# Keys spread over the heads by DMA, three moves handed to VectorE and a third softmax sum to GpSimd, in a transformer block on Trainium2

## The chip, the cores and the metric

The kernel runs on the 8 cores of one Trainium2 chip. Each core takes 4 of the 32 sequences ("tiles" of 128 tokens by 256 features) and shares nothing with the others. Each core has five engines with an in-order instruction stream each: TensorE (PE in the rows, PEld for its weight loads), VectorE (DVE), ScalarE (ACT), GpSimd (POOL) and SyncE (SP), which here only issues DMAs. They meet at semaphores. The metric is device time of the slowest core, in microseconds (us).

## The reference, cut to what matters

```python
# A: gated cross attention, 16 heads of 16 features, keys and values from ctx
q, k, v = split_heads(layernorm(x) @ Wq.T + bq), split_heads(ctx @ Wk.T + bk), split_heads(ctx @ Wv.T + bv)
scores = einsum('bhqd,bhkd->bhqk', q, k) / sqrt(16);  scores = where(mask, -1e9, scores)
x = x + tanh(g_xattn) * ((softmax(scores) @ v) @ Wo.T + bo)
# B: causal attention with rope on y = layernorm(x), then a mixture of experts
y = layernorm(x)
q, k, v = rope(y) @ Wq.T + bq, rope(y) @ Wk.T + bk, y @ Wv.T + bv
u = layer_norm(y + (softmax(causal(q k / sqrt(16))) @ v) @ out_proj.T + out_bias, ln1)
gates = softmax(u @ gate_w.T + gate_b);  the 2 best of 8 experts, each u @ expert_w[e].T + expert_b[e]
x = x + tanh(g_ffn) * layer_norm(u + sum of the 2 gated experts, ln2)
```

## The kernel before

A core works through eight attention phases, A for the cross attention and B for the causal one, in the order A0, A1, A2, B0, A3, B1, B2, B3 (the digit is the tile), and then through the experts, four pairs of experts for each tile. Every engine's stream is an order written out by hand in code, one call a line, so the order in which an engine meets its work is fixed when the kernel is written; each call waits on semaphores for its inputs. PSUM has eight banks: four hold the scores of one phase (4 heads to a bank), and four are "work banks", handed from use to use by the table `WORK_USES`; `FREED_BY` says which semaphore tells that a use's bank is free.

A phase goes as follows. TensorE writes the mask into the four score banks (`seed`) once the exponentials of the phase before have read them, then multiplies queries and keys (`scores`, 24 matmuls). Heads are 16 features wide but a matmul here takes strips of 32, two heads: so the keys are laid out twice, once with the features of the even heads kept and the odd ones zero, and once the other way, and each goes in as a high and a low part (`k_hi`, `k_lo`, 128x512 each). VectorE takes the row maxima of each bank (`maxima`, L931), ScalarE the exponentials (`exponentials`, 16 of 128x128), TensorE transposes the probabilities bank by bank (`transpose_probs`), ScalarE copies each bank to SBUF (`probs_copy`), TensorE multiplies with the values (`attend`). The softmax sums of banks 0 and 1 are made on GpSimd, by halving twice (`sum_quarters`, L1315 and L1317) with a last sum on VectorE (`inverse_sums`, L938); those of banks 2 and 3 come from ScalarE's accumulator, which adds an instruction to each exponential. Reciprocals are spread and transposed (`inverse_rows`, `inverse_t`, `inverse_copy`), VectorE divides (`divide`), TensorE projects, VectorE adds the residual (`finish_a`, `finish_b`) and takes the statistics for the next norm. GpSimd then adds epsilon (L1206), takes the inverse root (`inverse_root`, L1208) and normalises (`normalise`, L1212). For B it also does two of the three steps of the rope (`rope_odd` L1296, `rope_sum` L1302).

The keys take three steps: VectorE adds the bias, multiplies by the head mask and so writes the doubled form from PSUM (`keys`, L926, two instructions of 128x256); ScalarE rounds it (`keys_high`, `k_hi`, 128x512); GpSimd subtracts (`keys_low`, `k_lo`, L1307, 128x512). SyncE issues all loads (but three) in one list, with a single wait in it, ahead of the expert bias.

The experts are `expert_pair` on TensorE (six matmuls of 128x512) and `expert_sum` on VectorE (L1015), eight a tile, each adding to the one before.

## Time and profile before

| | |
|---|---|
| median of 3 runs | 124.82 us (124.69 to 125.31) |
| the profiled execution | 124.75 us |
| its span on core 0, the slowest | 123.0 us |
| spans of all cores | 121.9 to 123.0 us |
| TensorE busy | 106.5 us (87 %) |
| VectorE busy | 87.9 us (71 %) |
| ScalarE busy | 79.5 us (65 %) |
| GpSimd busy | 88.1 us (72 %) |
| granted TensorE clock, core 0 | 0.987 of full |

Busy is the time in which at least one instruction of the engine was under way; idle is the rest. TensorE's matmuls overlap, so that a new one can begin before the last has ended, and a small pause may not show at all. The span is from first to last instruction; the execution is 1.75 us longer than it.

### The profile page before, as it was taken

The numbers are of one execution on the slowest core, as the hardware profiler recorded it, in microseconds if no ns is written. First come the engines' busy times: TensorE is split into PE (matmuls) and PEld (weight loads), VectorE is DVE, ScalarE is ACT, GpSimd is POOL, SyncE is SP. The second block draws the span as 40 slices with busy tenths as digits, with TensorE's granted clock in tenths as the row PEclk, the third lists the DMA queues.
The fourth block names the chain that finished last, engine by engine and source line by source line (L and its number), as shares of the span: only waits on it lengthen the run. The fifth ranks groups of instructions, "written<-read, shape, count | busy, mean of one in ns | idle before, by whom it ended". The sixth has DMA issues, their size and how long they took to land.

```text
span 123.0 us, 3162 instructions; the slowest of 8 cores (121.9 to 123.0 us)
## 1 busy us (share of the span) xinstructions
PE 106.5 (87%) x1086; PEld 81.7 (66%) x1086; DVE 87.9 (71%) x233; ACT 79.5 (65%) x295; POOL 88.1 (72%) x148
## 2 busy tenths in 40 slices
PE   7978995899659989997989989999999999999700
PEld 2546993787449757785769758867867787778500
DVE  6135995365456685857596779958998998998863
ACT  2132898799929999899999979999983200120000
POOL 6357998999799899999999799999994802031020
PEclk9999999999999999999999999999999999999995
DMA  3799999992000000000000000000000010001101
GB/s 100 189 250 280 225 217 255 339 312 93 0 11 0 0 0 5 0 0 3 5 0 0 5 0 0 0 5 0 0 5 5 0 38 5 0 0 48 43 0 43
DMA packets 4207, 7.63 MB, mean 62 GB/s; under 512 B 728, under 2 KB 2400, under 8 KB 3936
## 3 DMA queue, kind: packets, MB, share of 16 engines
q1 hardware_dynamic: 3760, 7.23, 21.1%
q10 hardware_dynamic: 432, 0.20, 0.7%
q8 instruction: 9, 0.15, 0.5%
q14 instruction: 6, 0.05, 0.1%
HBM read 6.91 MB, written 0.52 MB: 60 GB/s over the span
## 4 chain that ended last, share of the span: by engine, by line
POOL 38%; DVE 23%; PE 15%; issue 10%; DMA 6%; ACT 3%; SPq 2%; POOLq 1%; DVEq 0%
DVE scratch L1015 11%; POOL normed L1212 7%; PE bank L287 6%; DMA x_in<-in_x 6%; POOL inv_sums L1315 5%; POOL k_lo L1307 4%; POOL scratch L1296 3%; POOL scratch L1317 3%; POOL base L1281 2%; PE bank L294 2%; ACT probs L683 2%; PE bank L411 2%; POOL inv_sums L1323 2%; POOL rstd_B L1208 2%; PE bank L299 2%
## 5 line engine op out<-in xcount | busy, mean ns | idle before, releaser
L693 ACT ACTIVATE probs_t<-bank 128x512 f32<-128x512 f32 x32 | 19.9, 671 | 2.4 <-PE bank L411 2.4
L683 ACT ACTIVATE probs<-bank,neg_max_A 128x128 f32<-128x128 f32 x64 | 20.6, 422 | 0.4 <-DVE neg_max_A L931 0.3
L683 ACT ACTIVATE probs<-bank,neg_max_B 128x128 f32<-128x128 f32 x64 | 20.6, 413 | 0.2 <-DVE neg_max_B L931 0.2
L411 PE MATMUL bank<-ident,probs 128*128 128x128 f32 x128 | 19.1, 278 | 1.0 <-ACT probs L683 0.6
L411 PEld LDWEIGHTS bank<-ident,probs 128*128 128x128 f32 x128 | 14.1, 140 | 4.5 <-issue 2.6
L1015 DVE SCALAR_TENSOR_TENSOR scratch<-bank,gates,scratch 128x256 f32<-128x256 f32 x32 | 15.3, 479 | 2.0 <-issue 0.3
L294 PE MATMUL bank<-w_experts_hi,u_hi 128*128 128x512 f32 x32 | 14.1, 439 | 0.1
L931 DVE TENSOR_REDUCE neg_max_B<-bank 128x4 f32<-128x512 f32 x16 | 10.3, 680 | 4.3 <-PE bank L402 4.3
L294 PE MATMUL bank<-w_experts_hi,u_lo 128*128 128x512 f32 x32 | 12.7, 396 | 0.0
L294 PE MATMUL bank<-w_experts_lo,u_hi 128*128 128x512 f32 x32 | 12.6, 395 | 0.0
L1315 POOL TENSOR_TENSOR inv_sums<-probs 128x256 f32<-128x256 f32 x16 | 11.8, 739 | 0.6
L931 DVE TENSOR_REDUCE neg_max_A<-bank 128x4 f32<-128x512 f32 x16 | 10.2, 679 | 1.3 <-PE bank L402 1.3
L1206 POOL TENSOR_SCALAR var_eps<-mean_var 128x1 f32<-128x1 f32 x8 | 1.5, 192 | 13.2 <-DVE mean_var L856 12.9
L1307 POOL TENSOR_TENSOR k_lo<-scratch,k_hi 128x512 fp32r<-128x512 f32 x8 | 10.4, 1294 | 0.4 <-ACT k_hi L672 0.2
L1265 POOL TENSOR_TENSOR w_experts_lo<-w_experts_f,w_experts_hi 128x512 fp32r<-128x512 f32 x8 | 10.2, 1285 | 0.1
L926 DVE SCALAR_TENSOR_TENSOR scratch<-bank,cols,head_mask 128x256 f32<-128x256 f32 x16 | 7.0, 476 | 4.6 <-POOL head_mask L1224 2.9
L430 PE MATMUL bank<-probs_t,values 128*32 128x128 f32 x256 | 10.1, 278 | 0.0
L683 ACT ACTIVATION_READ_ACCUMULATOR probs<-bank,neg_max_A 128x1 f32 x32 | 8.9, 279 | 0.0
L683 ACT ACTIVATION_READ_ACCUMULATOR probs<-bank,neg_max_B 128x1 f32 x32 | 8.8, 275 | 0.0
L1317 POOL TENSOR_TENSOR scratch<-inv_sums 128x128 f32<-128x128 f32 x16 | 7.5, 468 | 1.3
L430 PEld LDWEIGHTS bank<-probs_t,values 128*32 128x32 f32 x256 | 6.1, 109 | 2.5 <-issue 1.9
L672 ACT ACTIVATE k_hi<-scratch 128x512 fp32r<-128x512 f32 x8 | 5.6, 697 | 2.8 <-DVE scratch L926 2.8
(125 smaller groups left out, 270.3 us busy)
## 6 DMA issues: line engine op xcount, KB each, us to landing
w_experts_f<-in_experts SPq DMA_DIRECT2D x2, 1024.0 KB, 16.0
rows_B<-in_rows_B SPq DMA_DIRECT2D x1, 772.0 KB, 12.1
x_in<-in_x SPq DMA_DIRECT2D x4, 128.0 KB, 7.2
out<-x_in SPq DMA_DIRECT2D x4, 128.0 KB, 1.7
ctx_t<-in_ctxT SPq DMA_DIRECT2D x3, 128.0 KB, 7.4
rows_A<-in_rows_A SPq DMA_DIRECT2D x1, 257.0 KB, 7.6
w_Ak<-in_Ak SPq DMA_DIRECT2D x1, 256.0 KB, 3.2
w_Aq<-in_Aq SPq DMA_DIRECT2D x1, 256.0 KB, 6.6
```

Of the source, the lines that this page charges most:

```text
L294: done = pe.matmul(out_ap, l, r, start=n == 0, stop=n == len(terms) - 1)
L411: done = pe.transpose(bank[:, i * P:(i + 1) * P], probs[prob_slot(tag, t)][:, b * GROUP + i, :], ident[:])
L430: done = pe.matmul(bank[strip:strip + STRIP, c * P:(c + 1) * P], values[t][:, head_of(b, i), :], probs_t[prob_slot(tag, t)][:, b * GROUP + ...
L683: done = act.activation(probs[prob_slot(tag, t)][:, n, :], score_banks[b][:, i * P:(i + 1) * P], ACT.Exp, bias=neg_max[tag][t][:, n:n + 1] ...
L693: act.activation(probs_t[prob_slot(tag, t)][:, b * GROUP:(b + 1) * GROUP, :].rearrange("p h q -> p (h q)"), work_bank(f"{tag}_pt{b}", t)[: ...
L931: dve.tensor_reduce(neg_max[tag][t][:, b * GROUP:(b + 1) * GROUP], score_banks[b][:].rearrange("p (h k) -> p h k", k=P), AXIS_X, ALU.max, ...
L1015: dve.scalar_tensor_tensor(out=moe[t][e % 2], in0=work_bank(f"pair{e // 2}", t)[:, (e % 2) * EMBED:(e % 2 + 1) * EMBED], scalar=gates[t][: ...
L1212: pool.tensor_scalar(normed[t][:], src[t][:], mean_var[n][t][:, 0:1], rstd[n][t][:], ALU.subtract, ALU.mult).then_inc(sem[signal], 1)
L1265: pool.tensor_tensor(experts_lo[:, :, cut], experts_f[stage][:, :, at * EMBED:(at + 1) * EMBED], experts_hi[:, :, cut].bitcast(F32), ALU.s ...
L1307: pool.tensor_tensor(k_lo[t][:], k_heads[t], k_hi[t][:].bitcast(F32), ALU.subtract).then_inc(sem[tag + "_kl"], 1)
L1315: pool.tensor_tensor(half_sums[t], exps[:, :, 0:P // 2], exps[:, :, P // 2:P], ALU.add).then_inc(sem[tag + "_half"], 1)
L1317: pool.tensor_tensor(quarter_sums[t][:, b * GROUP:(b + 1) * GROUP, :], half_sums[t][:, :, 0:P // 4], half_sums[t][:, :, P // 4:P // 2], AL ...
```

## The change

The keys of all phases but A0 are no longer doubled by an engine. ScalarE now reads the keys from PSUM with the bias added and rounded (`keys_high`, two instructions of 128x128, like the queries), VectorE subtracts (`keys_low`, two of 128x128), and SyncE copies the even and odd partitions into a zeroed `k_masked` with two DMAs of 128 KB from SBUF to SBUF (`spread_keys`). For this the features of a pair of heads are interleaved, and the scale moves into the copies. VectorE zeroes `k_masked` of tiles 1 to 3 at the start. A0 keeps the three old steps, under new names.

Three moves go to VectorE: the copy of bank 3 of the transposed probabilities (from ScalarE), the normalisation for A and B, and the addition of epsilon (both from GpSimd). GpSimd sums three banks and ScalarE's accumulator one. The orders of all engines and the table of work banks are written anew. The core of the diff, with the new functions:

```diff
-POOL_SUMS = 2
+POOL_SUMS = 3
-COPIED_BY = ("act", "act", "act", "act")
+COPIED_BY = ("act", "act", "act", "dve")
-    ("A_k", 0, 0), ("A_x_t", 0, 1), ("A_q", 0, 2), ("A_k", 1, 3), ("A_k", 2, 0),
+    ("A_k", 0, 0), ("A_x_t", 0, 1), ("A_q", 0, 2), ("A_k", 1, 3), ("A_v", 0, 0),
-        k_hi, k_lo = (per_tile(f"k_{part}", [P, CHUNKS, 2, P], F32R) for part in ("hi", "lo"))
+        k_masked = per_tile("k_masked", [P, 2, 2, CHUNKS, P], F32R)
+        k_hi, k_lo = ([a[:, :, part] for a in k_masked] for part in range(2))
+        keys = [a[:].bitcast(F32R).rearrange("p (part c k) -> p part c k", part=2, c=CHUNKS) for a in scratch]
...
+            def spread_keys(tag, t):
+
+                sp.wait_ge(sem[tag + "_kl"], CHUNKS * (t + (tag == "B")))
+                if tag == "A":
+                    sp.wait_ge(sem["c_masked"], t)
+                for odd in range(2):
+                    sp.dma_start(k_masked[t][odd:P:2, odd].bitcast(F32), keys[t][odd:P:2].bitcast(F32)).then_inc(sem[f"{tag}_km{t}"], 16)
...
-                if c == 0:
-                    pe.wait_ge(sem[tag + "_kh"], t + 1)
-                    pe.wait_ge(sem[tag + "_kl"], t + 1)
+                if c == 0 and (tag, t) == ("A", 0):
+                    pe.wait_ge(sem["first_kl"], 1)
+                elif c == 0:
+                    pe.wait_ge(sem[f"{tag}_km{t}"], 32)
...
             def keys_high(tag, t):
-                act.wait_ge(sem[tag + "_kf"], CHUNKS * (t + 1))
-                act.activation(k_hi[t][:], k_heads[t], ACT.Copy).then_inc(sem[tag + "_kh"], 1)
+                act.wait_ge(sem[tag + "_k_mm"], t + 1)
+                if t == 0:
+                    act.wait_ge(sem["c_cols"], 2)
+                for c in range(CHUNKS):
+                    act.activation(keys[t][:, 0, c, :], work_bank(tag + "_k", t)[:, c * P:(c + 1) * P], ACT.Identity,
+                                   bias=k_col[tag][:, c:c + 1]).then_inc(sem[tag + "_kh"], 1)
...
+                dve.wait_ge(sem["mv_" + n], t + 1)
+                dve.tensor_scalar(var_eps[n][t][:], mean_var[n][t][:, 1:2], EPS, None, ALU.add).then_inc(sem["ve_" + n], 1)
...
+            def normalise(n, src, signal, t):
+                dve.wait_ge(sem["rs_" + n], t + 1)
+                dve.tensor_scalar(normed[t][:], src[t][:], mean_var[n][t][:, 0:1], rstd[n][t][:], ALU.subtract,
+                                   ALU.mult).then_inc(sem[signal], 1)
...
+            def keys_low(tag, t):
+
+                dve.wait_ge(sem[tag + "_kh"], CHUNKS * (t + (tag == "B")))
+                for c in range(CHUNKS):
+                    dve.scalar_tensor_tensor(out=keys[t][:, 1, c, :], in0=work_bank(tag + "_k", t)[:, c * P:(c + 1) * P],
+                                             scalar=k_col[tag][:, c:c + 1], in1=keys[t][:, 0, c, :].bitcast(F32), op0=ALU.add,
+                                             op1=ALU.subtract).then_inc(sem[tag + "_kl"], 1)
...
+            def zero_masked(t):
+                dve.memset(k_masked[t][:].bitcast(F32), 0.0).then_inc(sem["c_masked"], 1)
...
-            def keys_low(tag, t):
-
-                pool.wait_ge(sem[tag + "_kh"], t + 1)
-                pool.tensor_tensor(k_lo[t][:], k_heads[t], k_hi[t][:].bitcast(F32), ALU.subtract).then_inc(sem[tag + "_kl"], 1)
```

The new orders at three places. First GpSimd, before: from the low keys of tile 2 to the rope sum of tile 0 (a digit at the end of a name is the tile; `inv_sums<-probs` and `scratch<-inv_sums` are the two halvings of one bank, `x10` is the residual of tile 0).

```order
L1307 TENSOR_TENSOR k_lo2<-scratch2,k_hi2 128x512
L1315 TENSOR_TENSOR inv_sums1<-probs1 128x256
L1317 TENSOR_TENSOR scratch1<-inv_sums1 128x128
L1315 TENSOR_TENSOR inv_sums1<-probs1 128x256
L1317 TENSOR_TENSOR scratch1<-inv_sums1 128x128
L1281 TENSOR_TENSOR base1<-x_in,rows_A 128x256
L1206 TENSOR_SCALAR var_eps_B0<-mean_var_B0 128x1
L1208 TENSOR_TENSOR rstd_B0<-var_eps_B0,neg_half 128x1
L1323 TENSOR_SCALAR inv_sums1<-inv_heads_A1 128x256
L1212 TENSOR_SCALAR normed0<-x10,mean_var_B0,rstd_B0 128x256
L1296 TENSOR_TENSOR scratch0<-normed0,rope 128x128 x2
L1302 TENSOR_TENSOR scratch0<-scratch0 128x256
```

And now, from the first sum of A1 to the same rope sum:

```order
L1382 TENSOR_TENSOR inv_sums1<-probs1 128x256
L1384 TENSOR_TENSOR scratch1<-inv_sums1 128x128
L1279 TENSOR_TENSOR rstd_A3<-var_eps_A3,neg_half 128x1
L1382 TENSOR_TENSOR inv_sums1<-probs1 128x256
L1384 TENSOR_TENSOR scratch1<-inv_sums1 128x128
L1382 TENSOR_TENSOR inv_sums1<-probs1 128x256
L1384 TENSOR_TENSOR scratch1<-inv_sums1 128x128
L1279 TENSOR_TENSOR rstd_B0<-var_eps_B0,neg_half 128x1
L1368 TENSOR_TENSOR scratch0<-normed0,rope 128x128 x2
L1374 TENSOR_TENSOR scratch0<-scratch0 128x256
```

The low keys, the normalisation, the base and the epsilon are gone from ahead of the rope sum, the spreading of the reciprocals stands behind it, and a third pair of halvings is in. Second VectorE between the residual of tile 0 and the maxima of A2, before (`values` are the values with their bias, `neg_max_A2<-bank0` is the first maximum of A2):

```order
L964 SCALAR_TENSOR_TENSOR x10<-bank7,tanh_gains,base0 128x256
L854 BN_STATS stats_B0<-x10 128x6
L856 BN_AGGR mean_var_B0<-stats_B0 128x2
L938 TENSOR_REDUCE sums_A1<-scratch1 128x8
L942 RECIPROCAL inv_heads_A1<-sums_A1 128x16
L931 TENSOR_REDUCE neg_max_A2<-bank0 128x4
```

And now:

```order
L1013 SCALAR_TENSOR_TENSOR x10<-bank5,tanh_gains,base0 128x256
L883 BN_STATS stats_B0<-x10 128x6
L885 BN_AGGR mean_var_B0<-stats_B0 128x2
L887 TENSOR_SCALAR var_eps_B0<-mean_var_B0 128x1
L903 TENSOR_SCALAR normed3<-x_in,mean_var_A3,rstd_A3 128x256
L987 TENSOR_REDUCE sums_A1<-scratch1 128x12
L991 RECIPROCAL inv_heads_A1<-sums_A1 128x16
L903 TENSOR_SCALAR normed0<-x10,mean_var_B0,rstd_B0 128x256
L980 TENSOR_REDUCE neg_max_A2<-bank0 128x4
```

Epsilon and two normalisations now stand ahead of the first maximum of A2. Third SyncE, before: from the load of `w_Bq` to the first store.

```order
L224 DMA w_Bq<-in_Bq 128x512
L235 DMA rows_B<-in_rows_B 128x1544
L224 DMA w_Bv<-in_Bv 128x512
L224 DMA w_Bo<-in_Bo 128x512
L263 DMA gate_f<-in_gate_w 128x16
L265 DMA expert_bias<-in_expert_b 8x256 [waits s_c_gates]
L238 DMA w_experts_f<-in_experts 128x2048 x2
L242 DMA out<-x_in 128x256 [waits s_out] x4
```

And now, to the spreading of the keys of B0 (another pair, of A1, stands ahead of the rope's load, and three more behind):

```order
L236 DMA w_Bq<-in_Bq 128x512
L258 DMA k_masked<-scratch 64x512 [waits s_c_masked,s_A_kl]
L258 DMA k_masked<-scratch 64x512
L247 DMA rows_B<-in_rows_B 128x1544
L236 DMA w_Bv<-in_Bv 128x512
L236 DMA w_Bo<-in_Bo 128x512
L285 DMA gate_f<-in_gate_w 128x16
L250 DMA w_experts_f<-in_experts 128x2048 x2
L258 DMA k_masked<-scratch 64x512 [waits s_c_masked,s_A_kl]
L258 DMA k_masked<-scratch 64x512
L258 DMA k_masked<-scratch 64x512 [waits s_B_kl]
L258 DMA k_masked<-scratch 64x512
```

The loads behind `w_Bq` wait for the low keys of A2, and the keys of A3 and B0 are issued behind 2 MB of experts.

## Rows read from the trace of the kernel before

**Rows 1.** The page's first line.

```profile
span 123.0 us, 3162 instructions; the slowest of 8 cores (121.9 to 123.0 us)
```

**Rows 2.** Busy time in three stretches cut at the scores of B0 and B3.

```profile
12.50:41.70 29.20, 24.71 (x300) 20.12 (x296) 18.77 (x47) 25.14 (x101) 26.41 (x40) 1.00 0.54 151
41.70:81.80 40.10, 37.54 (x483) 29.03 (x484) 30.03 (x76) 38.23 (x145) 37.22 (x59) 1.00 0.01 2
81.80:123.00 41.20, 33.82 (x223) 26.55 (x223) 33.68 (x96) 13.11 (x47) 17.10 (x29) 0.96 0.04 14
```

In rows 2 the columns are the stretch, its length, then busy us (and instructions) of PE, PEld, DVE, ACT, POOL, then the granted clock, the DMA share and GB/s.

**Rows 3.** The chain that ended last: start, length, what.

```profile
32.18 1.23 POOL normed L1212
...
40.31 1.27 POOL k_lo L1307
```

**Rows 4.** TensorE's timeline: start, length, instruction, idle before.

```profile
11.55 0.39 PE L402 MATMUL bank<-k_hi,q_hi 32*128 32x256 f32 x4
...
35.78 0.44 PE L299 MATMUL bank<-ident,scratch 128*128 128x128 f32 x2 [1.45 <-POOL scratch L1302]
...
115.56 0.40 PE L294 MATMUL bank<-w_experts_lo,u_hi 128*128 128x512 f32 x1
115.80 0.39 PE L294 MATMUL bank<-w_experts_hi,u_lo 128*128 128x512 f32 x1
```

**Rows 5.** ScalarE's timeline.

```profile
22.64 1.14 ACT L683 ACTIVATE probs<-bank,neg_max_A 128x128 f32<-128x128 f32 x4
...
37.14 0.38 ACT L683 ACTIVATE probs<-bank,neg_max_A 128x128 f32<-128x128 f32 x1
...
37.48 0.39 ACT L683 ACTIVATE probs<-bank,neg_max_A 128x128 f32<-128x128 f32 x1
...
59.12 1.09 ACT L693 ACTIVATE probs_t<-bank 128x512 f32<-128x512 f32 x2
```

**Rows 6.** Groups of instructions: count, busy, mean ns of one.

```profile
L1315 POOL TENSOR_TENSOR inv_sums<-probs 128x256 f32<-128x256 f32 x16 | 11.8, 739 | 0.6
L1307 POOL TENSOR_TENSOR k_lo<-scratch,k_hi 128x512 fp32r<-128x512 f32 x8 | 10.4, 1294 | 0.4 <-ACT k_hi L672 0.2
L931 DVE TENSOR_REDUCE neg_max_B<-bank 128x4 f32<-128x512 f32 x16 | 10.3, 680 | 4.3 <-PE bank L402 4.3
L1317 POOL TENSOR_TENSOR scratch<-inv_sums 128x128 f32<-128x128 f32 x16 | 7.5, 468 | 1.3
L926 DVE SCALAR_TENSOR_TENSOR scratch<-bank,cols,head_mask 128x256 f32<-128x256 f32 x16 | 7.0, 476 | 4.6 <-POOL head_mask L1224 2.9 <-PE bank L287 1.8
L1212 POOL TENSOR_SCALAR normed<-x,mean_var_B,rstd_B 128x256 f32<-128x256 f32 x4 | 4.9, 1228 | 0.2
L915 DVE SCALAR_TENSOR_TENSOR q_lo<-bank,cols,q_hi 128x128 fp32r<-128x128 f32 x16 | 4.7, 334 | 0.2 <-ACT q_hi L667 0.2
L1030 DVE MEMSET values<- 128x512 f32 x4 | 1.9, 485 | 1.1 <-PEq L1498 1.0
```

**Rows 7.** VectorE's timeline.

```profile
10.43 0.43 DVE L854 BATCH_NORM_STATS2 stats_A<-x_in 128x6 f32<-128x256 f32 x1 [1.87 <-DMA x_in<-in_x]
...
33.50 0.43 DVE L898 TENSOR_TENSOR scratch<-normed,rope 128x256 f32<-128x256 f32 x1 [1.54 <-POOL normed L1212]
...
54.78 0.95 DVE L898 TENSOR_TENSOR scratch<-normed,rope 128x256 f32<-128x256 f32 x1
...
115.45 2.83 DVE L1015 SCALAR_TENSOR_TENSOR scratch<-bank,gates,scratch 128x256 f32<-128x256 f32 x5
...
118.78 0.18 DVE L856 BATCH_NORM_AGGREGATE mean_var<-stats 128x2 f32<-128x6 f32 x1
119.91 0.48 DVE L886 SCALAR_TENSOR_TENSOR normed<-scratch,mean_var,rows_B 128x256 f32<-128x256 f32 x1 [0.95 <-POOL rstd L1208]
```

**Rows 8.** DMA issues: size of one, median us from issue to landing.

```profile
w_experts_f<-in_experts SPq DMA_DIRECT2D x2, 1024.0 KB, 16.0
...
out<-x_in SPq DMA_DIRECT2D x4, 128.0 KB, 1.7
```

More of the change, by code:

```diff
@@ L27 @@
 SCALE = HEAD_DIM ** -0.5
+ROOT_SCALE = SCALE ** 0.5
 EPS = 1e-5
@@ L85, with freed_by @@
         FREED_BY[f"{_tag}_pt{_b}"] = (f"{_tag}_pt_{_engine}", COPIES[_engine], COPIED_BY[:_b + 1].count(_engine))
+def freed_by(use, t):
+    if (use, t) == ("A_k", 0):
+        return "first_kf", CHUNKS
+    name, each, place = FREED_BY[use]
+    return name, each * t + place
 SIGNALS = (
@@ L278, in take_work @@
                     if WORK_USES[n][2] == bank:
-                        name, each, place = FREED_BY[WORK_USES[n][0]]
-                        pe.wait_ge(sem[name], each * WORK_USES[n][1] + place)
+                        name, count = freed_by(*WORK_USES[n][0:2])
+                        pe.wait_ge(sem[name], count)
                         break
@@ L780, in scalar_program @@
+            y_copy(1)
+            queries("B", 1)
+            inverse_copy("A", 2)
+            exponentials("A", 3, 0)
+            keys_high("B", 1)
+            exponentials("A", 3, 1)
+            probs_copy("B", 0, 1)
+            exponentials("A", 3, 2)
+            probs_copy("A", 3, 0)
+            exponentials("A", 3, 3)
+            probs_copy("A", 3, 1)
+            probs_copy("A", 3, 2)
             probs_copy("B", 0, 2)
-            probs_copy("B", 0, 3)
-            exponentials("A", 3, 0)
@@ L799, in scalar_program @@
-            inverse_copy("A", 3)
-            keys_high("B", 2)
-            exponentials("B", 1, 2)
-            queries("B", 2)
+            y_copy(2)
+            exponentials("B", 1, 0)
+            inverse_copy("A", 3)
+            exponentials("B", 1, 1)
+            exponentials("B", 1, 2)
+            rope_copy(2)
             exponentials("B", 1, 3)
             probs_copy("B", 1, 0)
+            keys_high("B", 2)
+            queries("B", 2)
+            expert_high(3)
             u_high(0)
@@ L1091, in vector_program @@
-            maxima("A", 3, 3)
-            finish_b(0)
-            add_values("B", 1)
-            stats_u(0)
+            finish_a(2)
+            keys_low("B", 1)
+            maxima("A", 3, 3)
+            queries_low("B", 1)
+            add_values("B", 1)
+            stats_y(2)
+            probs_copy("B", 0, 3)
+            inverse_sums("B", 0)
+            inverse_sums("A", 3)
+            apply_y(2)
+            rope_even(2)
             maxima("B", 1, 0)
             maxima("B", 1, 1)
-            inverse_sums("A", 3)
+            probs_copy("A", 3, 3)
@@ L1098, in vector_program @@
+            divide("B", 0)
             maxima("B", 1, 2)
-            keys("B", 2)
-            apply_u(0)
             divide("A", 3)
             maxima("B", 1, 3)
+            finish_b(0)
+            stats_u(0)
+            finish_a(3)
+            stats_y(3)
+            apply_u(0)
+            keys_low("B", 2)
+            apply_y(3)
+            queries_low("B", 2)
             add_values("B", 2)
-            finish_a(3)
-            queries_low("B", 2)
-            stats_y(3)
+            u_low(0)
@@ L1417, in gpsimd_program @@
             expert_low(7)
+            residual(0)
+            base_b(3)
             inverse_root("1", 2)
@@ L1467 @@
     mask = a["mask_Bx1xSxS2_bk1"][:, 0]
-    by_head = np.concatenate([np.arange(h * HEAD_DIM, (h + 1) * HEAD_DIM) for h in HEAD_ORDER])
+    by_head = np.concatenate([np.stack([HEAD_DIM * h + np.arange(HEAD_DIM) for h in HEAD_ORDER[n:n + 2]], axis=1).reshape(-1)
+                              for n in range(0, HEADS, 2)])
     in_proj, in_bias = a["L0_ffn_in_proj_w"], a["L0_ffn_in_proj_b"]
```

608 lines of the change are left out of this document (301 added, 307 removed), and 3 rows, old and new, of the table WORK_USES.

## The prediction

> **What bounds the kernel now.** I read the busy times by stretch first, then the chain of waits, then the timelines of single engines. Cut at the scores of B0 and of B3, the span falls into three stages after a head of 12.5 us [rows 2]. In stage 1 (29.2 us: A0, A1, A2) the reader is to see that no engine is full: GpSimd 26.4, ScalarE 25.1, TensorE 24.7, VectorE 18.8. In stage 2 (40.1 us: B0, A3, B1, B2) three are: ScalarE 38.2, TensorE 37.5, GpSimd 37.2, and VectorE, at 30.0, is the one with room. In stage 3 (41.2 us: B3, the experts) TensorE and VectorE are busy for 33.8 and 33.7, the other two for less than half, and TensorE has its last matmul at 115.8 [rows 4] with VectorE five sums behind it [rows 7].
>
> The chain of waits says which of the engines of stage 1 sets its length: GpSimd. It runs through the normalisation of B0 at 32.18 and the low keys of B0 at 40.31 [rows 3], and the largest pause of TensorE, 1.45 us at 35.78, is for the rope sum of tile 0, which GpSimd makes [rows 4].
>
> **The change, stage by stage.** The prices first. An exponential costs ScalarE 0.25 us: four take 1.14, one is 0.38 long, so three steps are 0.76; with the accumulator the step is 0.34, from 37.14 to 37.48 [rows 5]. So 0.09 is saved for each of the 32 that lose it, not the length of the accumulator's instruction, which overlaps. Two bank copies on ScalarE take 1.09 [rows 5], one about 0.5; on VectorE a copy of the same bank isn't shown. The nearest row is the maximum over a whole bank, 0.68 [rows 6], the other bound 0.5; I take 0.65, since the maximum too reads 128x512 from PSUM. Low keys cost GpSimd 1.29, a normalisation 1.23, the halvings of one bank 0.74 + 0.47 = 1.21 [rows 6]. A normalisation on VectorE is not shown: it lies between its smallest instruction, 0.18, and a two-input one of the same size, 0.48 [rows 7]; I take 0.4, nearer the second, which is also 256 wide. Epsilon is one of the smallest, 0.2. The new low keys are two instructions like those of the queries, 0.33 each, in place of two of 0.48 [rows 6], so 0.28 less a phase. The last sum goes from 256 to 384 elements; 128 more are 0.14 by the same two rows. ScalarE's key step stays at two short for one long, and I put nothing for it.
>
> *Head.* VectorE zeroes three tiles of 128x1024, 1.0 us each by 0.485 for half of one [rows 6], while it waits for x. Without that cover they cost up to 1 us on the first normalisation. The low queries of A0 no longer stand behind the statistics that waited for x of tile 1 until 10.43 [rows 7], so the first scores, at 11.55 [rows 4], can come a little earlier. Net 0.2 us gained.
>
> *Stage 1.* GpSimd loses four low keys (5.2), four normalisations (4.9) and five epsilons (1.0) and gains three third banks (3.6): 26.4 becomes 18.9. ScalarE loses 12 accumulators (1.1) and two copies (1.0): 23.0. VectorE takes four normalisations (1.6), five epsilons (1.0), two copies (1.3) and 0.4 for wider sums, and gives back 1.1 on the keys: 22.0. TensorE stays at 24.7 and is now the fullest. It can give at most 29.2 - 24.7 = 4.5, at least nothing. I take 3.8, because the engine that held it falls by 7.5, and no other rises to TensorE's load; the rest stays as pauses.
>
> *Stage 2.* ScalarE loses 16 accumulators (1.4) and four copies (2.0), but two roundings of expert weights move in ahead of B3 (1.0): 35.8. GpSimd loses three low keys (3.9), three normalisations (3.7) and five epsilons (1.0), gains four third banks (4.8) and two low parts of experts, as long as low keys (2.6): 36.0. VectorE gets four copies (2.6), three normalisations (1.2), five epsilons (1.0), 0.6 of sums and two expert sums (0.57 each by five in 2.83 [rows 7], so 1.1), and gives back 0.8 on the keys and 0.4 with a value step that moves behind B3: 30.0 becomes 35.3. TensorE gets an expert pair ahead of B3, six matmuls 0.24 apart [rows 4], 1.4, and stands at 38.9. The four engines are levelled, none emptied: between 0 and 1.2 us can be gained, and I take 0.6. What is late next is VectorE's turn: behind each bank copy stand the remaining maxima of the next phase, for which ScalarE waits.
>
> *Stage 3.* VectorE gets two copies (1.3), the value step (0.4), six epsilons (1.1) and 0.1 of sums, and is rid of two expert sums (1.1): 1.8 more. At the end it stood 0.95 us waiting for the root of tile 3 [rows 7]; now the last step of tile 2, two instructions of 0.48, stands in that place, which takes the 0.95 off. Net 0.9 lost, if VectorE stays the last.
>
> The sum against the profiled execution (124.75 us: its span of 123.0 [rows 1] and 1.75 around it): 124.75 - 0.2 - 3.8 - 0.6 + 0.9 = 121.05, so 121.0. The median of the runs, 124.82, is 0.07 above that execution, too little to count.
>
> **The keys by DMA.** A copy costs two issues and a landing. No row shows SBUF to SBUF; a store of 128 KB, as much as one of the two, lands 1.7 us after its issue on an empty queue, and 1 MB of experts took 16.0 on a full one [rows 8]. On the path of B0 it takes the place of 1.29 of GpSimd and of the longer VectorE step, so I put it at the lower end with about 0.5 us of loss, within what stage 1 leaves. For A1 and A2 there is cover: the score banks are still being read by the exponentials. Keys of B0 stand behind the loads that waited for A2's low keys (3.3 MB). DMAs move 151 / 0.54 = 280 GB/s while they are busy [rows 2], so these take 12 us; begun at 22 they end at 34, about when B0's keys are ready.
>
> The Trainium skill ("DMA: Bandwidth & Descriptors", on the two cost components) puts a DMA at about 2.0 us fixed plus its bytes at 436 GB/s; by that the 256 KB of a tile would take 2.6 us, an estimate from that page, and the sum would be 0.9 us higher, if B0's were the only one without cover. This trace's 1.7 us for 128 KB is below the page's 2.3.
>
> **The rivals.**
>
> *VectorE becomes the bound (slower).* In stage 2 it has 10.1 us of pauses, in which it waits for scores, projections and reciprocals. If its strict order keeps all of them, because a bank copy or a normalisation waits with the maxima behind it, the stage grows to 35.3 + 10.1 = 45.4, 5.3 more, and the kernel takes 124.75 - 0.2 - 3.8 + 5.3 + 0.9 = 127.0. It decides from 43.2 us for the stage on, that is when 7.9 of the 10.1 us stay. For it: it gets the most work and has it at the end too. Against it: ScalarE and GpSimd ran at 95 and 93 % there, so these orders can fill an engine.
>
> *The keys come late.* If A2's low keys go out 3 us later than I take, or B0's copies queue behind the experts, B0's scores lose 3 us: 124.0. For it: 16.0 us for a landing. Against it: the 280 GB/s.
>
> *VectorE and GpSimd hold each other up.* The multiplication of the rope takes 0.43 alone and 0.95 at 54.78, while GpSimd sums a bank [rows 7]. If the four normalisations of stage 1 each lose that 0.52, the sum is 2.1 higher: 123.1. The Trainium skill says the same ("SBUF — State Buffer", on the two separate sides): the pair of ports that VectorE and GpSimd share is a lock held for a whole instruction, taken too by a VectorE instruction with one input that runs in a two-port mode. By that rule the moved normalisations are the kind that blocks; the rows show it for two inputs only.
>
> *More than forecast.* If stage 1 falls to TensorE's 24.7, stage 2 gives 1.6 and the extra of stage 3 lies in VectorE's pauses, it is 124.75 - 0.2 - 4.5 - 1.6 = 118.45. For it: a busy time with overlaps counts small pauses as work. Against it: stage 3 begins with VectorE behind.
>
> *No change.* Stage 2 gives back what stage 1 gains, since B0 begins 4 us earlier, but B3's scores need the residuals of three tiles all the same: 124.8.
>
> **How the numbers follow.** The forecast 0.47, more than forecast 0.12, VectorE as the bound 0.19, late keys 0.10, the lock 0.07, no change 0.05. Half a per cent, 0.62 us, is about what can be told from no change. Faster by over that (below 124.2): 0.47 + 0.12 + 0.07 and half of the late keys, 0.71. Slower (above 125.4): 0.19. Within: 0.10. The forecast's own range is 119.3 to 123.0, from 5.4 to 1.8 gained. The whole range reaches down to 118.2, near the case with more, and up to 126.0, where VectorE keeps 9.1 of its 10.1 us (44.4 for stage 2); beyond both lie some 2 in 10.
>
> **What would show it.** GpSimd off the chain before B0's scores, these at 37 to 38 in place of 41.7, and no pause of TensorE above 1 us for GpSimd there; a stage from B0's to B3's scores of 39 to 40 us with VectorE at 35; epsilon at 0.2, normalisations at 0.4 and bank copies at 0.65 on VectorE; key copies landing in about 2 us; 42 us from B3's scores to the end. It is wrong if VectorE's waits before its bank copies are what ScalarE's exponentials wait for, if TensorE waits for a key DMA by more than 1 us, or if the normalisations take 0.9.

## The result: 1.5 % slower, and the profile after

The changed kernel took 126.97 us (median), the kernel before on the same chip 124.89: ratio 1.0149, 95 % interval 1.0102 to 1.0196. In a second series of six executions it took 126.92 (126.61 to 127.55) against 124.89, ratio 1.0176 (1.0141 to 1.0211). The forecast was 121.0 and faster, so it missed by 6 us, outside its range (118.2 to 126.0) and on the wrong side. Some executions have cores at a lower granted clock or stand out by over 1.5 %, whatever the kernel (in the profiled one of the first series four cores stood at 0.84 to 0.86), so the rows of after are from the second series, and in all that follows a median is over all executions of a kernel and a ratio leaves such executions out.

First the page's head and the busy time of core 0, the slowest, in the three stretches of [rows 2], again cut at 12.5 and at the scores of B0 and of B3 (same columns).

```profile
span 124.9 us, 3179 instructions; the slowest of 8 cores (120.9 to 124.9 us)
...
PE 107.2 (86%) x1086; PEld 83.7 (67%) x1086; DVE 100.3 (80%) x268; ACT 72.7 (58%) x262; POOL 76.4 (61%) x135
```

```profile
12.50:44.40 31.90, 25.14 (x292) 20.42 (x290) 22.11 (x59) 24.37 (x92) 21.01 (x38) 0.89 0.57 171
44.40:83.00 38.60, 36.76 (x467) 29.27 (x467) 33.14 (x83) 33.04 (x124) 32.39 (x51) 1.00 0.06 23
83.00:124.90 41.90, 34.23 (x257) 27.22 (x241) 36.61 (x107) 11.77 (x42) 17.02 (x26) 0.98 0.04 13
```

Against [rows 2], stage 1 is 31.9 us long in place of 29.2, with less work on GpSimd (21.0 for 26.4) and the clock at 0.89. Stage 2 is 38.6 for 40.1, 1.5 shorter. Stage 3 is 41.9 for 41.2, 0.7 longer. So the loss lies in stage 1, the one that was to bring the gain. The spans have also drawn apart: 120.9 to 124.9 us over the cores, where before they were 121.9 to 123.0 [rows 1], and the slowest counts.

The chain of waits of core 0 from the sending of A2's keys to the matmuls that make A3's (start, length, what):

```profile
20.64 0.47 SPq L258
21.11 0.04 issue
21.16 1.74 SPq L258
22.89 0.04 issue
22.93 1.66 SPq L247
...
25.58 7.60 DMA gate_f<-in_gate_w
...
33.84 2.05 PE bank L314 x8
```

No arithmetic engine holds it from 20.6 to 33.2 us. SyncE sends the keys of A2 when they are ready (L258, 20.64), only then may it issue `rows_B` (L247) and the loads behind it, and the chain waits 7.60 us for a load of 8 KB, the gate weights. Who reads them so early is in the timelines of ScalarE and TensorE:

```profile
25.21 1.78 ACT L730 ACTIVATE probs_t<-bank 128x512 f32<-128x512 f32 x3
33.20 0.22 ACT L759 ACTIVATE gate_parts<-gate_f 128x16 fp32r<-128x16 f32 x1 [6.21 <-DMA gate_f<-in_gate_w]
33.33 0.37 ACT L674 ACTIVATE normed_t<-bank 128x256 f32<-128x256 f32 x1
33.59 2.17 ACT L720 ACTIVATE probs<-bank,neg_max_A 128x128 f32<-128x128 f32 x8
```

```profile
10.76 0.51 PE L430 MATMUL bank<-k_masked,q_hi 32*128 32x256 f32 x8
...
26.13 0.51 PE L430 MATMUL bank<-k_masked,q_hi 32*128 32x256 f32 x8
...
33.84 2.05 PE L314 MATMUL bank<-ctx_t,w_Ak 128*128 128x128 f32 x8 [5.35 <-ACT normed_t L674]
...
44.43 0.51 PE L430 MATMUL bank<-k_masked,q_hi 32*128 32x256 f32 x8 [0.97 <-DMA k_masked<-scratch]
```

The rounding of the gate weights (`gate_high`, L759) had been moved ahead of the exponentials of A2; the first to read its result is GpSimd, at 48.7, over 20 us after ScalarE has come to it. ScalarE stands in front of it for 6.21 us, with all of A2's exponentials behind it, and TensorE for 5.35. Up to there the change gains: A2's scores come at 26.13, before at 29.30. Then B0's, before at 41.76, come at 44.43. The eight cores wait between 3.3 and 6.4 us at this place, and here their spans part: B0's scores start at 40.5 to 44.4, and from there to B3's all eight take 38.5 to 38.6 us, and 41.8 to 42.0 more to the end.

The pause costs once more. Four stretches of that core:

```profile
26.00:30.00 4.00, 2.49 (x62) 1.79 (x46) 3.97 (x10) 0.99 (x3) 2.91 (x5) 1.00 0.96 214
30.00:34.00 4.00, 0.16 (x1) 0.20 (x2) 0.90 (x2) 0.80 (x4) 0.00 (x0) 0.63 0.99 281
34.00:38.00 4.00, 4.00 (x30) 3.25 (x31) 0.61 (x2) 2.68 (x11) 2.89 (x6) 0.51 0.92 326
38.00:42.00 4.00, 4.00 (x34) 3.85 (x34) 2.40 (x8) 4.00 (x18) 2.26 (x4) 1.00 0.34 132
```

TensorE works from 33.84 on, but at a granted clock of 0.51 (1.2 GHz) until about 38. The Trainium skill ("TensorE: Matmul & The Clock Gate", on what is actually happening) calls the slow clock the default, which activity lifts; this trace agrees, with 1.00 before the pause and 0.63 and 0.51 in it and behind it.

The new operations by group, to set beside [rows 6], and two rows of DMA issues to set beside [rows 8]:

```profile
L999 DVE COPY probs_t<-bank 128x512 f32<-128x512 f32 x8 | 5.4, 680 | 0.1
L957 DVE SCALAR_TENSOR_TENSOR q_lo<-bank,cols,q_hi 128x128 fp32r<-128x128 f32 x16 | 4.8, 343 | 1.9 <-ACT q_hi L695 1.9
...
L974 DVE SCALAR_TENSOR_TENSOR scratch<-bank,cols,scratch 128x128 fp32r<-128x128 f32 x14 | 4.2, 344 | 8.0 <-ACT scratch L703 8.0
...
L1082 DVE MEMSET k_masked<- 128x1024 f32 x3 | 2.7, 912 | 0.5 <-issue 0.3 <-POOL head_mask L1290 0.2
```

```profile
L903 DVE TENSOR_SCALAR normed<-x_in,mean_var_A,rstd_A x4: 233/448/534, 7.0 to 25.8; 128x256 f32<-128x256 f32 x4
L903 DVE TENSOR_SCALAR normed<-x,mean_var_B,rstd_B x4: 319/407/742, 26.9 to 69.1; 128x256 f32<-128x256 f32 x4
```

```profile
w_experts_f<-in_experts SPq DMA_DIRECT2D x2, 1024.0 KB, 11.6
k_masked<-scratch SPq DMA_DIRECT2D x14, 128.0 KB, 2.3
...
gate_f<-in_gate_w SPq DMA_DIRECT2D x1, 8.0 KB, 7.6
```

(The three numbers of L903 are the shortest, median and longest in ns.) The prices hold: bank copy 0.68 (taken 0.65), low keys 0.34 (0.33), zeroing 0.91 (1.0), epsilon 0.15 (0.2), normalisation 0.45 and 0.41 (0.4), one of eight at 0.74. The key copies land in 2.3 us (median; 1.9 to 4.3), 0.6 above the 1.7 that a store gave.

### The profile page after: what moved, and what is told of

The parts are those of the page before. It is cut to its first block, busy times and chain, and to the rows that moved or that the text cites. A ratio compares the mean times of both kernels' runs of the same rounds, so it can differ in the third digit from the quotient of the medians.

```text
span 131.0 us, 3179 instructions; the slowest of 8 cores (121.7 to 131.0 us)
## 1 busy us (share of the span) xinstructions
PE 117.3 (90%) x1086; PEld 93.4 (71%) x1086; DVE 101.9 (78%) x268; ACT 73.6 (56%) x262; POOL 76.2 (58%) x135
## 4 chain that ended last, share of the span: by engine, by line
PE 71%; DVE 9%; DMA 7%; POOL 4%; issue 3%; SPq 2%; ACT 1%; DVEq 0%; POOLq 0%
PE bank L314 20%; PE bank L321 18%; PE bank L439 9%; DMA gate_f<-in_gate_w 7%; PE bank L458 5%; PE bank L335 5%; PE bank L430 5%; PE bank L326 4%; PE bank L492 2%; PE bank L414 2%; DVE scratch L1064 2%; DVE neg_max_A L980 1%; POOL w_experts_lo L1337 1%; DVE chosen L1052 1%; DVE stats L883 1%
## 5 line engine op out<-in xcount | busy, mean ns | idle before, releaser
L1382 POOL TENSOR_TENSOR inv_sums<-probs 128x256 f32<-128x256 f32 x24 | 17.6, 735 | 10.0 <-ACT probs L720 8.8
L439 PEld LDWEIGHTS bank<-ident,probs 128*128 128x128 f32 x128 | 16.3, 151 | 2.2 <-ACT probs L720 0.5
L1279 POOL TENSOR_TENSOR rstd<-var_eps,neg_half 128x1 f32<-128x1 f32 x8 | 4.6, 570 | 17.9 <-DVE var_eps L887 17.9
L730 ACT ACTIVATE probs_t<-bank 128x512 f32<-128x512 f32 x24 | 14.2, 663 | 1.1 <-PE bank L439 1.0
L1384 POOL TENSOR_TENSOR scratch<-inv_sums 128x128 f32<-128x128 f32 x24 | 11.1, 460 | 1.9
L974 DVE SCALAR_TENSOR_TENSOR scratch<-bank,cols,scratch 128x128 fp32r<-128x128 f32 x14 | 4.2, 344 | 7.2 <-ACT scratch L703 7.2
L314 PE MATMUL bank<-ctx_t,w_Ak 128*128 128x128 f32 x32 | 5.3, 318 | 4.6 <-ACT normed_t L674 4.6
L314 PEld LDWEIGHTS bank<-ctx_t,w_Ak 128*128 128x128 f32 x32 | 4.8, 226 | 5.3 <-issue 5.1
L321 PEld LDWEIGHTS bank<-w_experts_hi,u_hi 128*128 128x128 f32 x32 | 7.0, 219 | 1.5 <-issue 0.2
L321 PEld LDWEIGHTS bank<-w_experts_hi,u_lo 128*128 128x128 f32 x32 | 7.0, 218 | 1.4
```

Of the source, the lines that this page charges most:

```text
L314: done = pe.matmul(out_ap, left[c], right[c], start=c == 0, stop=c == CHUNKS - 1)
L321: done = pe.matmul(out_ap, l, r, start=n == 0, stop=n == len(terms) - 1)
L439: done = pe.transpose(bank[:, i * P:(i + 1) * P], probs[prob_slot(tag, t)][:, b * GROUP + i, :], ident[:])
L730: act.activation(probs_t[prob_slot(tag, t)][:, b * GROUP:(b + 1) * GROUP, :].rearrange("p h q -> p (h q)"), work_bank(f"{tag}_pt{b}", t)[: ...
L1382: pool.tensor_tensor(half_sums[t], exps[:, :, 0:P // 2], exps[:, :, P // 2:P], ALU.add).then_inc(sem[tag + "_half"], 1)
L1384: pool.tensor_tensor(quarter_sums[t][:, b * GROUP:(b + 1) * GROUP, :], half_sums[t][:, :, 0:P // 4], half_sums[t][:, :, P // 4:P // 2], AL ...
```

## The experiments

Theory T: the loads and the key transfers share SyncE's one list and one queue, and what hangs on it late makes ScalarE or TensorE stand. Rival V, from the prediction: VectorE has become the bound. Each kernel was timed beside the kernel before, in four series in which that took 124.43 to 124.89 us; the ratios are to it, so kernels of different series are compared by their ratios. "B0", "B3" and "end" are the medians over the eight cores of the start of those scores and of the last VectorE instruction, in the profiled execution:

| kernel | us (median) | ratio (95 %) | B0 | B3 | end |
|---|---|---|---|---|---|
| before | 124.89 | 1 | 41.3 | 81.3 | 119.9 |
| changed | 126.92 | 1.018 (1.014 to 1.021) | 42.8 | 81.4 | 120.7 |
| gate copy late | 126.40 | 1.013 (1.009 to 1.018) | 41.1 | 81.8 | 121.0 |
| gate load first | 126.61 | 1.015 (1.011 to 1.018) | 40.1 | 80.5 | 119.8 |
| warm matmuls | 126.03 | 1.010 (1.006 to 1.013) | 42.3 | 81.0 | 120.3 |
| keys between the loads | 122.46 | 0.977 (0.973 to 0.981) | 37.6 | 76.9 | 116.2 |
| + gates later | 121.97 | 0.976 (0.974 to 0.979) | 37.4 | 75.8 | 115.2 |
| + B0's keys first | 121.06 | 0.971 (0.967 to 0.974) | 37.5 | 76.3 | 115.7 |

**The changed kernel again.** No edit.

> The changed kernel once more, for an undisturbed profile. Theory (T): ScalarE stands at the rounding of the gate weights for 4 to 6 us until the 8 KB of gate weights land, and TensorE runs at half its clock for some 4 us behind that; time 125 to 127.5. Rival (V, VectorE is the bound): the same time, but the wait for the gate weights is short or absent.

Measured: 126.92 us, the rows above. The wait is there on every core, 3.3 to 6.4 us, and the half clock behind it.

**The gate copy late.** ScalarE rounds the gate weights behind its first expert copy.

```diff
-            gate_high()
             x_copy(3)
...
             expert_high(0)
+            gate_high()
```

> The rounding of the gate weights on ScalarE moved from ahead of the copy of x of tile 3 to behind the rounding of the first expert, where the weights have long landed. T: the wait of 4 to 6 us goes, the clock stays at full, and the time falls by 5 to 7 us, to 119 to 121. V: the wait is cover for VectorE's load, and what ScalarE gains it loses again at the maxima: less than 2 us.

Measured: 126.40 us, 0.5 us below the changed kernel and 5 above what T expected. A miss, and the most telling one. ScalarE's wait is gone, and another stands 10 us further on. SyncE and TensorE of core 2 (the slowest), then TensorE's clock there:

```profile
24.56 2.02 SPq L285 DMA_DIRECT2D gate_f<-in_gate_w  x1
26.62 1.26 SPq L250 DMA_DIRECT2D w_experts_f<-in_experts  x2
32.75 3.13 SPq L258 DMA_DIRECT2D k_masked<-scratch  x4
```

```profile
41.88 0.80 PE L430 MATMUL bank<-k_masked,q_hi 32*128 32x256 f32 x8 [3.64 <-DMA k_masked<-scratch]
```

```profile
38.00:42.00 4.00, 0.36 (x20) 0.12 (x4) 0.70 (x2) 2.85 (x8) 3.60 (x6) 0.86 0.53 207
42.00:46.00 4.00, 4.00 (x30) 3.33 (x31) 2.40 (x5) 1.63 (x7) 0.41 (x1) 0.50 0.00 0
46.00:50.00 4.00, 4.00 (x46) 2.85 (x46) 2.04 (x4) 2.40 (x11) 3.77 (x8) 0.78 0.00 0
```

The keys of A3 and B0 are issued at 32.75 to 35.9, while the 2 MB of experts asked for at 26.62 are still under way, and TensorE waits 3.0 to 4.6 us for B0's (on core 0 3.5). In the changed kernel ScalarE's wait came first and hid this one down to 0.97. It is the prediction's rival "the keys come late", behind a wait that none of its cases held.

The second wait alone does not eat up the gain. By the table B0's scores come 1.7 us earlier than in the changed kernel (41.1 for 42.8), but from there to B3's it takes 40.7 us for 38.6. The low clock of the last two rows stands just there; the next run shows what it costs.

**The gate load first.** The copy stays early; its 8 KB are loaded ahead of all loads that wait for keys.

```diff
+            sp.dma_start(gate_f[:], dram["gate_w"]).then_inc(sem["ld_gate"], 16)
             spread_keys("A", 1)
...
-            sp.dma_start(gate_f[:], dram["gate_w"]).then_inc(sem["ld_gate"], 16)
```

> The order of ScalarE as in the changed kernel; only the load of the gate weights is issued before the first pair of key copies, so that it no longer waits for the low keys of A1 and A2 nor stands behind 1.3 MB of other loads. T: the same as moving the rounding, 119 to 121. If the place in ScalarE's order cost something of its own, this one stays above the other by that.

Measured: 126.61 us, the same miss by the other way: no wait for the gate weights, and 1.8 to 4.7 us for B0's keys. The cores of this one execution tell the wait and the clock apart (us; the clock is that of the stretch from 42 to 46):

| core | 0 | 1 | 2 | 3 | 4 | 5 | 6 | 7 |
|---|---|---|---|---|---|---|---|---|
| wait for B0's keys | 4.7 | 1.8 | 2.7 | 2.8 | 4.0 | 3.3 | 3.5 | 3.3 |
| clock | 0.50 | 1.00 | 1.00 | 0.68 | 0.50 | 1.00 | 0.58 | 0.50 |
| from B0's to B3's scores | 40.7 | 38.5 | 38.6 | 40.5 | 40.9 | 38.6 | 40.8 | 41.2 |
| span | 124.5 | 118.9 | 120.2 | 122.0 | 123.7 | 120.8 | 122.7 | 123.1 |

The three cores whose clock stayed up take 38.5 to 38.6 us for the stage, as all cores of the changed kernel do; the five whose clock fell take 1.9 to 2.6 more. So a lost clock costs some 2 us here, on top of the wait. Core 5 waited longer than core 3 and kept its clock.

**Warm matmuls.** The changed kernel with 16 matmuls of ones on TensorE, whose results nobody reads, in the place where it waits.

```diff
             attend("A", 1, 1)
+            stay_warm(16)
             A_k(3)
```

> The changed kernel with 16 matmuls of 128x512 on constants ahead of the keys of A3, in the time in which TensorE would stand still; the wait for the gate weights stays. T: granted clock 1.0 through 30 to 40 us, and the part of the loss that belongs to the clock comes back: 1 to 2.5 us below the changed kernel, the rest (the wait itself, 4 to 6 us) stays. If the clock is not on the path: no change.

Measured: 126.03 us, 0.9 below the changed kernel, intervals apart. Core 6, which waits 6.0 us for the gate weights:

```profile
30.00:34.00 4.00, 3.45 (x15) 1.51 (x16) 1.88 (x4) 0.05 (x1) 0.77 (x2) 1.00 1.05 317
34.00:38.00 4.00, 3.36 (x37) 2.82 (x38) 0.67 (x3) 4.00 (x17) 2.14 (x4) 1.00 0.90 320
```

Same wait, clock 1.00 behind it. So at this place the clock costs about 0.9 us, just under the 1 to 2.5 expected, and the rest of the loss is the wait itself.

**Keys between the loads.** The gate copy late, and the keys of A3 and B0 between the two megabytes of experts.

```diff
             load_experts(0)
-            load_experts(1)
             spread_keys("A", 3)
             spread_keys("B", 0)
+            load_experts(1)
```

> The changed kernel with ScalarE's copy of the gate weights behind its first expert copy, as in the kernel before it, and besides SyncE sends the keys of A3 and B0 between the two megabytes of expert weights instead of behind both. Theory T (loads and keys wait for each other in one queue; each wait makes TensorE stand and halves its clock after it): the 3.5 us wait for B0's keys goes down to 1 us or less, since the first megabyte, asked for at about 26.6, is through by 34; B0's scores start at about 38 instead of 42.4, the granted clock stays above 0.9 from 30 to 45, and the time is 120 to 122.5 us. Theory V (VectorE has become the bound of the second and third stage): B0's scores start early but VectorE gives the lead back by the third stage, and the time stays at 124.5 to 126.5 us.

Measured: 122.46 us, ratio 0.977, 4 % below the changed kernel. B0's scores stand at 37.6, and the waits for its keys are 1.8 us at most (core 2; there the clock stood at 0.63 from 38 to 42, on core 0 at 1.00). Core 0, the three stages and the clock:

```profile
12.50:37.90 25.40, 24.90 (x318) 20.27 (x314) 22.66 (x62) 23.76 (x92) 20.80 (x37) 1.00 0.64 177
37.90:77.70 39.80, 36.74 (x483) 29.27 (x467) 33.67 (x85) 34.21 (x127) 33.42 (x53) 1.00 0.15 49
77.70:119.70 42.00, 34.26 (x257) 27.22 (x241) 36.64 (x107) 11.77 (x42) 17.02 (x26) 0.97 0.04 13
```

One line moved in SyncE's list, on top of the late copy, brings what the copy alone did not: taking away the first wait was not enough. (The keys between the loads with the copy still early were not run.) That rules V out as the cause, since VectorE's work is the same in all these kernels.

**The fourth bank copied by ScalarE again**, in that kernel.

```diff
-COPIED_BY = ("act", "act", "act", "dve")
+COPIED_BY = ("act", "act", "act", "act")
```

(with the eight `probs_copy(..., 3)` taken out of VectorE's order and put into ScalarE's.)

> The same kernel, but the fourth bank of each head group is copied by ScalarE in all eight tiles as in the kernel before the change, not by VectorE: 8 x 0.69 = 5.5 us leave VectorE and go to ScalarE. Theory V: VectorE is the bound behind 50 us, so the time falls by 2 to 5 us against the other kernel. Theory T: VectorE has little to give, and ScalarE's copies stand between its exponentials, so the time is the same within 1 us or up to 2 us longer.

Measured: 126.13 us, ratio 1.013 (1.010 to 1.017), 3.7 us above the kernel with the keys between by the medians, 4.5 by the ratios. V is refuted in its strong form, and T expected at most 2. TensorE of core 0 waits 2.44 us for probabilities, and ScalarE is at copies:

```profile
56.32 0.64 PE L458 MATMUL bank<-probs_t,values 128*32 128x128 f32 x16 [2.44 <-issue]
```

```profile
54.10 2.13 ACT L730 ACTIVATE probs_t<-bank 128x512 f32<-128x512 f32 x4
```

Four copies now stand in a row there, after the last exponentials. (That the matmul waits for them is read from the two rows; the profile names no releaser.) This pause of 2.4 to 2.5 us is there on all eight cores, and by the table's measure (B0's scores 38.6, B3's 80.5, end 120.3) the stage in which it lies is 2.6 us longer. So most of the loss is this place, which I chose; how much is left for ScalarE's load, the run doesn't part.

**The first gates later.** In the kernel with the keys between, the choice of tile 0's gates stands behind three maxima of B2 on VectorE, and TensorE and ScalarE take them later.

```diff
-            transpose_gates(0)
             B_k(3)
             project_o("B", 1)
             B_q(3)
-            bias(0)
+            transpose_gates(0)
             expert_pair(0, 0)
+            bias(0)
...
-            gate_choice(0)
             maxima("B", 2, 0)
             divide("B", 1)
             maxima("B", 2, 1)
             maxima("B", 2, 2)
+            gate_choice(0)
```

> The kernel with the keys between the expert loads, and in it the choice of the first tile's gates taken off the front of VectorE's queue: VectorE finds the maxima of B2's first three banks ahead of it, TensorE transposes these gates behind B3's queries and takes the first expert pair ahead of the bias, ScalarE copies them behind B3's queries. Theory V for this place (VectorE's 3 us from its bank copy to the gates are the path at 65 to 69 us): TensorE's wait of 1.4 us for the gates and ScalarE's of 1.9 us for B2's maxima go, and the time falls by 0.8 to 1.6 us against the kernel without this edit. Rival (these waits are slack that the third stage gives back anyway, since VectorE's sum of work is the same): the time stays within 0.4 us.

Measured: 121.97, ratio 0.976 against 0.977 without the edit: nothing that can be told. The two waits are really gone (on core 6 TensorE had 1.39 us for the gates at 69 us, ScalarE 1.92 for the maxima). Whether the time comes back later, as the rival says, stays open: in the two profiled executions B3's scores come 1.1 earlier and the end 1.0.

**B0's keys ahead of A3's**, in that kernel.

```diff
-            spread_keys("A", 3)
             spread_keys("B", 0)
+            spread_keys("A", 3)
```

> The kernel with the gates later, and in it SyncE sends B0's keys ahead of A3's, which are read only 8 us later. Theory T: B0's keys land 1.2 to 1.6 us earlier, TensorE's last wait for a key transfer (1.0 to 1.8 us) falls under 0.3 us, and the time falls by 0.5 to 1.5 us against the kernel without the swap. Rival (B0's scores then wait for y or for ScalarE's queries instead): within 0.4 us of it.

Measured: 121.06, ratio 0.971 (0.967 to 0.974), 0.9 below the one without it in the same series (0.7 by the ratios, whose intervals just touch). The number is inside what T expected, the way to it is not: TensorE's longest wait for keys (of B0, or of B2 on core 0) is still 1.0 to 1.3 us on five cores, where under 0.3 was expected, and by the table B0's scores come no earlier (37.5 for 37.4). So what the swap gives, if anything, is not explained. This is the fastest of all: 3 % below the kernel before, and 4.6 % below the changed one by the two ratios.

**The kernel before, gate copy early.** The one edit that made ScalarE stand, alone.

```diff
+            gate_high()
             exponentials("A", 2, 0)
```

> The kernel before the change, with the one edit of the changed one that made ScalarE stand: its copy of the gate weights goes ahead of the exponentials of A2. Here no load waits for keys. Theory T: the gate weights are in the core's memory well before 29 us, ScalarE doesn't stand there (under 0.3 us), and the time is that of the kernel before within 0.5%. If the place of the copy alone were the cause, ScalarE would stand there for 2 us or more and the time would be 1 to 2 us longer.

Measured: 126.26 us (125.01 to 127.05), ratio 1.011 (1.007 to 1.015). The mechanism is as T says: no wait in front of the copy, since the load went out at 11.9 us.

```profile
31.60 0.33 ACT L722 ACTIVATE gate_parts<-gate_f 128x16 fp32r<-128x16 f32 x1
```

The time is not: the profiled execution (125.01) looks like the kernel before, three of the five took 126.26 or more, and no trace shows why. In two of these a single core took 124.5 or 124.6 us and the other seven 121.9 to 122.7. Two of 44 executions of the kernel before have such a core too; whether the edit makes it more frequent, five don't tell. That 1 % stays unexplained.

**The kernel before, loads held.** The same, and SyncE waits for low keys as it does in the changed kernel, with nothing to send.

```diff
+            sp.wait_ge(sem["A_kl"], 2)
             sp.dma_start(rope[:], dram["rope"]).then_inc(sem["ld_rope"], 16)
...
+            sp.wait_ge(sem["A_kl"], 3)
             load_rows(rows_B, "rows_B", "ld_rows_B")
```

> The kernel before the change with ScalarE's copy of the gate weights early and, as the one thing more, SyncE made to wait for A1's low keys ahead of the rope load and for A2's ahead of rows_B, with no key transfer at all. Theory T: held to about 28 us, the gate weights land behind 1.3 MB at 35 to 37 us, so ScalarE stands 3 to 6 us from about 31.5, TensorE's clock halves behind its pause, and the time is 3 to 6 us above the kernel before. Rival (the key transfers themselves, or the place of the copy, made the changed kernel slow): no wait over 1 us, and the time of the kernel with the early copy alone, 125 to 126.3 us.

Measured: 130.16 us, ratio 1.040 (1.037 to 1.043). Core 4:

```profile
27.07 0.33 SPq L235 DMA_DIRECT2D rows_B<-in_rows_B  x1
...
28.39 1.23 SPq L265 DMA_DIRECT2D gate_f<-in_gate_w  x1
```

```profile
37.15 0.22 ACT L724 ACTIVATE gate_parts<-gate_f 128x16 fp32r<-128x16 f32 x1 [5.92 <-DMA expert_bias<-in_expert_b]
```

(Here one semaphore counts the gate weights and the bias behind them.) ScalarE stands 5.92 us, without a single key transfer, and 2.5 to 6.6 on the other cores of this execution, the slowest of the four (132.03 us; the others took 129.70 to 130.49). SyncE's two waits make the stall by themselves, with the early copy that reads what they hold; by the two ratios they cost 2.9 %, 3.6 us, beside the early copy alone, whose own 1 % is open.

**GpSimd sums two banks again**, in the fastest kernel.

```diff
-POOL_SUMS = 3
+POOL_SUMS = 2
...
-            sum_quarters("A", 0, 2)
```

(and the other seven third banks.)

> The fastest kernel so far (keys of B0 first, between the expert loads, gates later), with one part of the change undone: GpSimd sums two banks of each softmax and ScalarE's accumulators two, as in the kernel before. It takes 8 x 1.2 = 9.6 us from GpSimd, adds 32 accumulators at 0.09 us (2.9 us) to ScalarE and takes a quarter of a reduction from VectorE in each tile. If ScalarE's work is what the changed kernel's middle stage hangs on, as the prediction took it (0.35 us a tile), the time rises by 1 to 2.5 us; if GpSimd's longer chain to the inverse sums hangs in the path, the time falls by up to 1 us; within 0.4 us, neither does.

Measured: 122.15, ratio 0.983 (0.979 to 0.987) against 0.971: 1.3 % or 1.6 us slower. The third bank on GpSimd is worth that, and almost all of it lies ahead of B0, whose scores come at 38.6 in place of 37.5. Core 0 up to there:

```profile
12.50:38.60 26.10, 25.27 (x319) 20.21 (x318) 22.52 (x60) 25.16 (x104) 17.57 (x32) 1.00 0.61 169
```

GpSimd has 3 us less to do than with three banks and the kernel is slower, with ScalarE at 25.2 of 26.1 (22.9 of 25.0 on core 0 of the fastest kernel). So behind the change it is no longer GpSimd that this stage hangs on.

**Normalisations on GpSimd again**, in the fastest kernel: the eight `apply_x` and `apply_y` stand behind the inverse roots in GpSimd's order.

```diff
             def normalise(n, src, signal, t):
-                dve.wait_ge(sem["rs_" + n], t + 1)
+                pool.wait_ge(sem["rs_" + n], t + 1)
...
```

> The same fastest kernel, with one part of the change undone: the normalisations of x and y are made by GpSimd behind its root, as in the kernel before (1.22 us each there, against 0.2 to 0.5 us on VectorE). If the move is what brought A1's and A2's scores forward (they pass through GpSimd's normalisations in the chain of waits of before) the time rises by 2 to 5 us. If VectorE is the engine that bounds the second half, taking 8 x 0.4 us from it gives back part of that, and the time is within 1 us.

Measured: 127.30, ratio 1.020 (1.016 to 1.024), 5 % or 6.2 us slower, more than expected. Core 2 in the three stages:

```profile
12.50:40.50 28.00, 24.07 (x294) 19.32 (x292) 20.48 (x54) 23.68 (x90) 25.05 (x41) 1.00 0.53 152
40.50:81.30 40.80, 37.33 (x487) 29.59 (x471) 32.27 (x82) 35.44 (x128) 36.84 (x56) 1.00 0.15 51
```

By the table's measure B0's scores come at 41.3 and B3's at 81.8, so stage 1 is 3.8 us longer than in the fastest kernel and stage 2 is 1.7 longer; on this core GpSimd is back at 25.1 of 28.0 and at 36.8 of 40.8. Of the three parts undone one by one this is the largest, and it takes work off VectorE. It is measured with the third bank still on GpSimd, so with two banks there it could be worth less. The keys by DMA were not undone; what they give by themselves is not measured.

## Why the prediction was wrong, step by step

*What bounds the kernel before* was right: GpSimd in stage 1. The last run shows it from the other side: with the normalisations back on GpSimd, stage 1 is 3.8 us longer. The run before it shows that the bound has moved: there GpSimd is relieved, and the time rises.

*The step that failed is "The keys by DMA"*, in three points.
- It said that the loads behind `w_Bq` wait for A2's low keys, and asked only what this does to B0's keys. It did not ask who reads the held loads, and when. The gate weights were among them, and ScalarE's new order reads them ahead of A2's exponentials (it comes to them at 27.0; before, at 48.9). This cost 3.3 to 6.4 us of wait where the sum had nothing, and not the 0.5 put on the key transfers. None of the rivals had it.
- "Begun at 22 they end at 34, about when B0's keys are ready": the transfers ran at 214, 281 and 326 GB/s in the three stretches from 26 to 38, and were not through before 38. The 280 GB/s and the 12 us for 3.3 MB were right; the start was not. On core 0 SyncE sent A2's keys first (20.64 to 22.89), then took 1.66 us to issue `rows_B`, and hardly a byte moved just before 26:

```profile
24.00:26.00 2.00, 2.00 (x31) 1.53 (x29) 1.51 (x6) 2.00 (x11) 1.54 (x3) 1.00 0.03 4
```

  Two key transfers go out behind them, one after the other, 3.0 to 3.8 us for four issues. The forecast put 0.5 us on this; alone, with the gate copy out of the way, it is 3.0 to 4.6. The rival "the keys come late" had this mechanism and 3 us for it, at a chance of 0.10.
- No case priced TensorE's clock behind a long pause: about 0.9 us in the changed kernel, 1.9 to 2.6 where the pause lies ahead of B0's scores.

*The other terms held in their net*, as the kernel with both waits taken away shows. By the medians over the cores against before: B0's scores 37.6 for 41.3, so 3.7 gained where -0.2 and -3.8 were put; from B0 to B3 39.3 for 40.0, 0.7 gained for 0.6; from B3 to the end 39.3 for 38.6, 0.7 lost for 0.9. Its 122.46 us is still 1.4 above the forecast. The metric takes the slowest core: its span (120.3, core 2) is 1.5 above the median one (118.8) in that profile, where before it was 0.5 (123.0 for 122.5), so the drawing apart of the cores accounts for some 1.0 of the 1.4. Core 2 waits 1.82 us for B0's keys; why core 0, which has no such wait, is slower than most is open. And the loads behind the 0.6 of stage 2 were put too high: on core 0 TensorE does 36.7 us there for 38.9 put, ScalarE 34.2 for 35.8, GpSimd 33.4 for 36.0, VectorE 33.7 for 35.3. With over 3 us of room on every engine the stage still gives only 0.7, so that this term came out is luck in part.

*VectorE as the bound* (0.19) did not happen: in the changed kernel it has 33.1 us of work in stage 2 where 35.3 was put, and the stage got shorter, from 40.1 to 38.6. That the result lies at 127.0, just this rival's number, is chance. *The lock*: seven of eight normalisations took 0.53 or less, one 0.74, so no 0.9; in stage 1, where each was to lose 0.52 on top of its 0.4, none is above 0.53.

*What would show it wrong* had the right test: a wait for a key DMA over 1 us. For B0's keys it is 0.97 at most in the changed kernel (for B2's 1.2, on cores 1 and 4), and appears in full only once the wait ahead of it is gone.

## What to carry to other kernels

When a queue's issuer gets a new wait, list every transfer behind it in that queue and every first reader of each, down to the smallest, on every engine's new order; a load of 8 KB that stands behind 1.3 MB can stop an engine that all others wait for. A transfer that depends on computed data is cheap by itself and dear by its neighbours: put it ahead of bulk that is read later, or between its pieces. And take away all the waits of a chain before judging a change, since the first hides the next.
